# State of chunk 0 ahead of its scores, and nine of the last output tile's twelve matmuls ahead of the last product with values

## The chip, the cores and the metric

The kernel runs on one NeuronCore of a Trainium2 chip. What counts is the device time of one execution in microseconds (us); several runs are made, and their median is taken. Separate from these, one execution is recorded by the hardware profiler, and the traces below come from it.

The engines are named as in the profile: PE is the matrix engine (PEld its weight loads), DVE the vector engine, ACT the scalar engine, POOL GpSimd, SP the engine that issues most transfers. Each works off its own queue in order, and semaphores tie the queues together.

## What is computed

The input x has 4 rows of 512 tokens with 512 features. It is normalised to `xn`, and the output is x + attention(xn) + experts(xn). The expert part stands at the end of the kernel and isn't touched. The attention has 32 query heads in 8 groups, each group sharing one key and one value head, and works in chunks of 128 tokens. Cut to what matters here:

```
q, k, v = xn @ Wq.T, xn @ Wk.T, xn @ Wv.T         # q and k are then turned by rope
G       = cumsum(decay exponents) within a chunk
scores  = q_c @ k_c.T                             # 128 x 128 per head and chunk
y_intra = (scores * exp(G_i - G_j), causal) @ (v * dt)
cstate  = (k_c * exp(Glast - G)).T @ (v * dt)
state   = state * exp(Glast) + cstate             # carried from chunk to chunk
y_inter = (q_c * exp(G)) @ state before the chunk
y       = (y_intra + y_inter) / rms(...) * gnorm_w * silu(xn @ Wg.T)
out     = y @ Wo.T
```

## The kernel before

**Tiling and stages.** The kernel works in two halves of two rows each. A half has 16 steps, one for each head group `kv` and row `b` (row 0, then row 1). I number the 32 steps from 0 to 31, so even steps are row 0 and odd ones row 1; steps 0 and 16 open a half (`first` in the code). Between the halves and at the end stand flushes, the shared expert and the routed experts. Tiles are 128 x 512: four heads of 128.

Projections, output tiles and the products with values are made as three matmuls of split numbers (`mm3`, lines L1211 to L1213), so `project` is 12 matmuls and an output tile is 12 (3 for each of 4 heads). The scores (`SC`, L1344) and the chunk states (`CS`, L1354) are single fp32 matmuls, which the trace lists as 2 instructions each. The product with the carried state (`YE`, L1365) is 8 instructions.

**PE's queue in a step**, all written out by hand: projection of k; sums of squares of the step before (L1294); projection of v; wait for `roperd` 1; `proj_q(0)`; transposes of v (L1400); the scales of the step before, spread over the lanes (L1307); `proj_q(1)`; transposes of k (L1410); `proj_q(2)`, `proj_q(3)`; output tile 0 of the step before; `proj_g(0)`; wait for `rope` 5; scores of chunk 0. Then for each chunk c: its state (c < 3), `inter(c)` (c > 0), `proj_g(c + 1)`, `intra(c)`, the scores of chunk c + 1, and output tile c + 1 of the step before. Of output tile 3 the first two heads (six matmuls) follow the scores of chunk 3, and the other two stand at the end of the step, behind `intra(3)`. `intra(c)` is the product with values: `YI<-wfh,vh` and two more in the trace. In steps 0 and 16 there are no output tiles. The bank of each result is fixed: `PJ` two banks for projections, one each for `SC`, `TR`, `YI`, `YE`, `CS`, `OU`.

**What stands between scores and product.** DVE multiplies the scores with the decays (`weigh`, L1764) and makes the gate (`gated`, L1781); ACT makes the high part `wfh` (L1073); DVE makes the low part `wfl` (L1825), and `intra` waits for it (`wlo`).

**DVE's queue around the end of a step**: `y` of chunk 3 (L1856), `u` of chunks 0 to 2 (L1874), `late_acc(3)` (L1728, waits for output tile 3), `u` of chunk 3, the copy `hcoef` (L1770), then `rope(0)` of the next step: L1751, L1752, L1753, L1756. The end of L1753 is `roperd` 1, for which PE's `proj_q(0)` waits. Later `rope(4)` ends with `rope` 5, for which the scores of chunk 0 wait. Behind `wfl` of chunk 0 come `late_acc(0)`, the copy of the state (`st`, L1841), which the state of chunk 1 waits for, and `y` of chunk 0 (L1859).

**ACT and POOL there.** ACT squares y of chunk 3 (`square`, L1012) and then makes the high parts of two pieces of weights (`split_hi`, L862). In steps of row 1 these go to `woh`, which the last output tile reads, so ACT waits for that tile first (`before("oproj", 4)`). POOL makes the low parts of the same pieces (`split_lo`, L714), adds masks (`gm`, L744) and makes `zl`, the low part of the output tiles' input (L460). In the second half POOL also issues the scatter of the routing table, after the mask that follows `wfl` of chunk 0.

Of the kernel before, what the change touches and what calls it, by code (L numbers as in the profile page):

```python
# [18 lines left out]
HG = H // KV  # L19
# [33 lines left out]
def build(nc, x, order, wq, wg, wkv, wo, wlog, dtb, alog, gnw, rb, rbias, ws1, wm, brow, b1, b2, rtab, cos, sin,  # L53
          gdram, xnd, xts, coefd, rld, bdram, slotmap, part, osd, out):
    ctx = ExitStack()
    with ctx:
# [1151 lines left out]
        def _(pe):  # L1208
            def mm3(out_, a_hi, a_lo, b_hi, b_lo, first, last):

                nc.tensor.matmul(out_, a_hi, b_hi, start=first, stop=False)  # L1211
                nc.tensor.matmul(out_, a_hi, b_lo, start=False, stop=False)  # L1212
                return nc.tensor.matmul(out_, a_lo, b_hi, start=False, stop=last)  # L1213
# [56 lines left out]
            def turn_decays(r):  # L1270
                pe.wait_ge(gcum_made, r + 1)
                for i in range(2):
                    ins = nc.tensor.transpose(LG[r][:, i * P:(i + 1) * P], gcum[r][:, i * P:(i + 1) * P], ident[:])
                ins.then_inc(gtr, 1)

            def out_proj(at, c, heads=range(HG), hi=zh, lo=zl, bank=OU):

                if heads[0] == 0:
                    at.wait("zlo", c + 1)
                    if c == 0:  # L1280
                        at.before("accd", 4)
                    elif hi is zh:
                        at.wait("accd", c)
                for h in heads:
                    hs = slice(h * P, (h + 1) * P)
                    ins = mm3(bank[:], hi[:, hs], lo[:, hs], woh[:, h, :], wol[:, h, :], h == 0, h == HG - 1)
                if heads[-1] == HG - 1:
                    ins.then_inc(S["oproj"], 1)
# [21 lines left out]
            def step(half, kv, b, first=False):  # L1310
                        s = half * STEPS + kv * ROWS + b
                        at = At(pe, s, half)
# [18 lines left out]
                        def proj_g(j):  # L1331
                            hs = slice(j * P, (j + 1) * P)
                            project(j % 2, [wgh[:, k, hs] for k in range(KC)], [wgl[:, k, hs] for k in range(KC)])

                        def scores(c):

                            if c == 0:
                                at.before("wsc", 4)
                                if not first:
                                    at.wait("z", 4)  # L1340
                            else:
                                at.wait("wsc", c)
                            cs = slice(c * P, (c + 1) * P)
                            nc.tensor.matmul(SC[:].rearrange("p (h i) -> p h i", h=HG), kf[:, cs], qf[:, :, cs],  # L1344
                                             start=True, stop=True).then_inc(S["score"], 1)

                        def chunk_state(c):
                            at.wait("vw", c + 1)
                            if c == 0:
                                at.wait("kn", 1)  # L1350
                                at.before("stt", 3)
                            else:
                                at.wait("stt", c)
                            nc.tensor.matmul(CS[:], knf[:, c, :], vwf[:], start=True, stop=True).then_inc(S["cstate"], 1)  # L1354

                        def inter(c):
                            at.wait("stt", c)
                            if c == 1:
                                at.before("yt", 3)
                            else:  # L1360
                                at.wait("yt", c - 1)
                            cs = slice(c * P, (c + 1) * P)
                            for h in range(HG):
                                hs = slice(h * P, (h + 1) * P)
                                ins = nc.tensor.matmul(YE[:, hs], states[c - 1][:, hs], qf[:, h, cs], start=True,  # L1365
                                                       stop=True)
                            ins.then_inc(S["yinter"], 1)

                        def intra(c):
                            at.wait("wlo", c + 1)  # L1370
                            if c == 0:
                                at.wait("vlo", 1)
                                at.before("y", 4)
                            else:
                                at.wait("y", c)
                            cs = slice(c * P, (c + 1) * P)
                            mm3(YI[:], vh[:, cs], vl[:, cs], wfh[:], wfl[:], True, True).then_inc(S["yintra"], 1)
# [48 lines left out]
                        proj_g(0)  # L1426
                        if first and half == 0:
                            turn_decays(1)
                        at.wait("rope", 5)
                        scores(0)  # L1430
                        for c in range(NCH):
                            if c < 3:
                                chunk_state(c)
                            if c:
                                inter(c)
                            if c < 3:
                                if c == 0:
                                    at.wait("roperd", 5)
                                else:
                                    at.wait("gated", c)  # L1440
                                proj_g(c + 1)
                            intra(c)
                            if c < 3:
                                scores(c + 1)
                            if first:
                                continue
                            if c < 2:
                                out_proj(at, c + 1)
                            elif c == 2:
                                out_proj(at, 3, range(HG // 2))  # L1450

                        if not first:
                            out_proj(at, 3, range(HG // 2, HG))

            def attention(half):
                step(half, 0, 0, True)
                step(half, 0, 1)
                with pe.Fori(1, KV) as kv:
                    for b in range(ROWS):
                        step(half, kv, b)  # L1460
# [65 lines left out]
            at = At(pe, STEPS, 0)  # L1526
# [58 lines left out]
            at = At(pe, 2 * STEPS, 1)  # L1585
# [592 lines left out]
```

## Time and profile before

| | us |
|---|---|
| three runs | 2142.85, 2143.27, 2147.7 |
| their median | 2143.27 |
| the profiled execution | 2140.56 |
| its span in the trace | 2138.7 |
| PE busy | 2027.8 (95%) |
| DVE busy | 1632.4 (76%) |
| ACT busy | 1117.9 (52%) |
| POOL busy | 882.3 (41%) |
| PE's share of the chain that ended last | 87% |

The span runs from the first instruction to the last one of the profiled execution; its own time is 1.9 us longer. Durations of matmuls overlap in the trace, so I read a matmul's cost from the distance of starts, not from its listed length. Weight loads stand beside the matmuls and show only where they couldn't be made ahead. A gap of an engine is listed with the instruction that follows it and with what ended it; gaps under 0.15 us are not listed.

### The profile page before, as it was taken

What the parts mean: (1) busy time and instruction counts of PE and PEld (TensorE: products, weight loads), DVE (VectorE), ACT (ScalarE), POOL (GpSimd) and SP (SyncE); (2) the same over time, 40 slices, a digit from 0 to 9 for tenths busy, and PEclk for the clock granted to TensorE, in tenths of its full rate; (3) what the DMA queues carried; (4) which work ended last, traced back from release to release, by engine and by line L of the source; (5) the groups of instructions that cost most, each with busy time, mean ns of one, the idle gap of its engine ahead of it and who ended that gap; (6) DMA issues with size and microseconds to landing.
All of it is one profiled execution on the core that took longest, in us unless ns stands there. A gap on an engine that the chain in (4) does not pass through costs nothing.

```text
span 2138.7 us, 31966 instructions
## 1 busy us (share of the span) xinstructions
PE 2027.8 (95%) x9216; PEld 1501.7 (70%) x9216; DVE 1632.4 (76%) x2896; ACT 1117.9 (52%) x2347; POOL 882.3 (41%) x705
## 2 busy tenths in 40 slices
PE   5799999999999999999899999999999999999992
PEld 3577777777777777766677777777777777677771
DVE  5887777777777777767877777777777777648886
ACT  5455555555555555542454555555555454537881
POOL 2243434434343434343254444444444444435661
PEclk9899999999999999999999999999999999999996
DMA  6312121212121212135121212121212121218668
GB/s 246 105 56 56 47 59 48 59 49 59 44 64 38 69 36 69 38 93 183 40 70 40 69 39 69 39 69 39 68 36 68 39 65 38 79 65 307 213 215 318
DMA packets 147515, 182.05 MB, mean 85 GB/s; under 512 B 12935, under 2 KB 89319, under 8 KB 147454
## 3 DMA queue, kind: packets, MB, share of 16 engines
q1 hardware_dynamic: 137310, 155.52, 24.9%
q0 software_dynamic: 8704, 25.21, 3.3%
q10 hardware_dynamic: 1440, 0.58, 0.1%
q8 instruction: 29, 0.48, 0.1%
q14 instruction: 32, 0.26, 0.0%
HBM read 152.90 MB, written 28.37 MB: 85 GB/s over the span
## 4 chain that ended last, share of the span: by engine, by line
PE 87%; DVE 6%; ACT 2%; issue 2%; DMA 2%; POOL 1%; ACTq 0%; SPq 0%; DVEq 0%; POOLq 0%
PE PJ L1211 14%; PE PJ L1213 14%; PE PJ L1212 14%; PE SC L1344 5%; PE OU L1211 5%; PE OU L1212 5%; PE OU L1213 5%; PE CS L1354 4%; PE YE L1365 3%; PE YI L1211 2%; DVE gm L1764 2%; PE OU L1307 2%; PE YI L1212 2%; PE YI L1213 2%; PE TR L1294 1%
## 5 line engine op out<-in xcount | busy, mean ns | idle before, releaser
L460 POOL TENSOR_TENSOR zl<-yb,zh 128x512 fp32r<-128x512 f32 x122 | 158.0, 1295 | 350.1 <-ACT zh L960 349.9
L744 POOL TENSOR_TENSOR gm<-gbc,amask 128x512 f32<-128x512 f32 x128 | 180.0, 1406 | 172.2 <-DVE wfl L1825 156.7
L1211 PE MATMUL OU<-woh,zh 128*128 128x512 f32 x488 | 226.6, 464 | 1.3 <-POOL zl L460 1.3
L1211 PE MATMUL PJ<-xnh,wqh 128*128 128x512 f32 x544 | 221.8, 408 | 4.5 <-DVE t L1753 2.7
L1211 PE MATMUL PJ<-xnh,wgh 128*128 128x512 f32 x512 | 221.4, 432 | 2.9 <-issue 2.9
L1213 PE MATMUL PJ<-xnh,wql 128*128 128x512 f32 x544 | 213.5, 393 | 0.0
L1212 PE MATMUL PJ<-xnl,wqh 128*128 128x512 f32 x544 | 213.3, 392 | 0.0
L960 ACT ACTIVATE zh<-yb 128x512 fp32r<-128x512 f32 x122 | 76.6, 628 | 249.2 <-PE OU L1213 180.8
L1213 PE MATMUL PJ<-xnh,wgl 128*128 128x512 f32 x512 | 203.5, 397 | 0.0
L1212 PE MATMUL PJ<-xnl,wgh 128*128 128x512 f32 x512 | 203.0, 397 | 0.0
L1856 DVE TENSOR_TENSOR yb<-YI,yb 128x512 f32<-128x512 f32 x96 | 66.4, 692 | 175.2 <-PE YI L1213 175.0
L1213 PE MATMUL OU<-woh,zl 128*128 128x512 f32 x488 | 191.4, 392 | 0.0
L1212 PE MATMUL OU<-wol,zh 128*128 128x512 f32 x488 | 191.3, 392 | 0.0
L1764 DVE SCALAR_TENSOR_TENSOR gm<-SC,hcoef,gm 128x128 f32<-128x128 f32 x512 | 144.2, 344 | 57.8 <-PE SC L1344 57.8
L714 POOL TENSOR_TENSOR wol<-stage,woh 128x512 fp32r<-128x512 f32 x64 | 98.9, 1555 | 166.2 <-ACT woh L862 166.2
L979 ACT ACTIVATE gm<-gm,hcoef 128x128 f32<-128x128 f32 x512 | 162.1, 388 | 2.5 <-POOL gm L744 2.5
L1751 DVE TENSOR_TENSOR t<-PJ,cosb 128x512 f32<-128x512 f32 x160 | 109.6, 685 | 70.5 <-PE PJ L1213 59.8
L714 POOL TENSOR_TENSOR wgl<-stage,wgh 128x512 fp32r<-128x512 f32 (+1 forms) x72 | 110.9, 1552 | 123.9 <-ACT wgh L862 123.9
L1007 ACT ACTIVATE gate<-PJ 128x512 f32<-128x512 f32 x128 | 75.6, 590 | 140.8 <-PE PJ L1213 140.7
L993 ACT ACTIVATE vwh_f<-vf,hcoef 128x128 f32<-128x128 f32 x384 | 121.9, 388 | 51.0 <-PE CS L1354 51.0
L1756 DVE TENSOR_TENSOR qh_f<-t,qh_f 128x512 f32<-128x512 f32 x128 | 144.8, 1131 | 4.4
L1211 PEld LDWEIGHTS PJ<-xnh,wqh 128*128 128x128 f32 x544 | 102.3, 188 | 54.4 <-issue 24.4
(544 smaller groups left out, 5339.7 us busy)
## 6 DMA issues: line engine op xcount, KB each, us to landing
gbc<-decay_exponents SPq DMA_DIRECT2D x128, 256.0 KB, 4.8
stage<-in_wq SPq DMA_DIRECT2D x72, 256.0 KB, 4.1
stage<-in_wg SPq DMA_DIRECT2D x64, 256.0 KB, 2.6
stage<-in_wo SPq DMA_DIRECT2D x64, 256.0 KB, 2.6
gbc<-in_wm SPq DMA_DIRECT2D x48, 256.0 KB, 3.2
stage<-in_wkv SPq DMA_DIRECT2D x34, 256.0 KB, 2.6
experts<-in_wm SPq DMA_DIRECT2D x16, 512.0 KB, 6.5
experts<-expert_rows SPq DMA_DIRECT2D x16, 512.0 KB, 13.1
```

The source lines that it names most:

```text
L460: nc.gpsimd.tensor_tensor(lo[:], yb[:, c, :], hi[:].bitcast(F32), ALU.subtract).then_inc(S["zlo"], 1)
L714: g.tensor_tensor(lo_out, stage[:, n[1], 0:lo_out.shape[-1]], hi_out.bitcast(F32), ALU.subtract).then_inc(wsplit_lo, 1)
L744: g.tensor_tensor(gm[:, c % 2, :].rearrange("p (h i) -> p h i", h=HG), gbc[:, c % 2, :].rearrange("p (h i) -> p h i", h=HG), amask[:].unsq ...
L979: ins = a.activation(gv, gv, ACT.Exp, bias=head(0, c, h))
L993: ins = a.activation(vwf[:, h * P:(h + 1) * P], vf[:, c * P:(c + 1) * P], ACT.Copy, scale=head(2, c, h))
L1211: nc.tensor.matmul(out_, a_hi, b_hi, start=first, stop=False)
L1212: nc.tensor.matmul(out_, a_hi, b_lo, start=False, stop=False)
L1213: return nc.tensor.matmul(out_, a_lo, b_hi, start=False, stop=last)
L1344: nc.tensor.matmul(SC[:].rearrange("p (h i) -> p h i", h=HG), kf[:, cs], qf[:, :, cs], start=True, stop=True).then_inc(S["score"], 1)
L1751: v.tensor_tensor(t1[:], PJ[bank][:], cosb[:], ALU.mult)
L1756: v.tensor_tensor(turned, t1[:], turned, ALU.add).then_inc(S["rope"], 1)
L1764: ins = v.scalar_tensor_tensor(gm[:, c % 2, hs], SC[:, hs], head(1, c, h), gm[:, c % 2, hs], ALU.mult, ALU.mult)
```

## The change

Two edits, both in PE's queue. The state of chunk 0 moves ahead of the wait for `rope` 5 and of the scores of chunk 0. Of output tile 3, three heads (nine matmuls) instead of two stand ahead of `inter(3)` and `intra(3)`, and one head (three matmuls) behind them.

```diff
@@ -1426,10 +1426,11 @@
                         proj_g(0)
                         if first and half == 0:
                             turn_decays(1)
+                        chunk_state(0)
                         at.wait("rope", 5)
                         scores(0)
                         for c in range(NCH):
-                            if c < 3:
+                            if 0 < c < 3:
                                 chunk_state(c)
                             if c:
                                 inter(c)
@@ -1447,10 +1448,10 @@
                             if c < 2:
                                 out_proj(at, c + 1)
                             elif c == 2:
-                                out_proj(at, 3, range(HG // 2))
+                                out_proj(at, 3, range(HG - 1))
 
                         if not first:
-                            out_proj(at, 3, range(HG // 2, HG))
+                            out_proj(at, 3, range(HG - 1, HG))
```

`HG` is 4.

## Rows read from the trace of the kernel before

**Rows 1.** the page: chain that ended last, share of the span by engine
```profile
PE 87%; DVE 6%; ACT 2%; issue 2%; DMA 2%; POOL 1%; ACTq 0%; SPq 0%; DVEq 0%; POOLq 0%
```

**Rows 2.** waits of PE: total us, times, longest us
```profile
PE YI L1211 <- DVE wfl L1825: 13.0, 32, 1.7
...
PE OU L1307 <- issue: 7.5, 2, 3.8
...
PE PJ L1211 <- DVE t L1753: 2.7, 2, 1.8
...
PE CS L1354 <- DVE st L1841: 2.5, 1, 2.5
...
PE OU L1211 <- POOL zl L460: 1.3, 1, 1.3
```

**Rows 3.** timeline, PE, step 18, chunk 3: start, duration, instruction, [idle]
```profile
1145.32 1.02 PE L1344 MATMUL SC<-qh_f,t 128*128 128x512 f32 x2
...
1147.57 1.06 PE L1365 MATMUL YE<-qh_f,stl_f 128*128 128x128 f32 x8
1148.95 0.53 PE L1211 MATMUL YI<-wfh,vh 128*128 128x512 f32 x1 [0.32 <-DVE wfl L1825]
1149.31 0.40 PE L1212 MATMUL YI<-wfl,vh 128*128 128x512 f32 x1
```

**Rows 4.** timeline, DVE, end of step 18, start of 19
```profile
1148.20 0.69 DVE L1825 TENSOR_TENSOR wfl<-gm,wfh 128x512 fp32r<-128x512 f32 x1
...
1149.98 0.69 DVE L1856 TENSOR_TENSOR yb<-YI,yb 128x512 f32<-128x512 f32 x1 [0.48 <-PE YI L1213]
...
1154.10 1.27 DVE L1770 COPY hcoef<-coef 128x64 f32 x1
...
1157.09 0.68 DVE L1753 TENSOR_TENSOR t<-PJ,sinb 64x512 f32<-64x512 f32 x1
```

**Rows 5.** timeline, PE, first matmuls of proj_q(0) in step 19
```profile
1157.92 0.41 PE L1211 MATMUL PJ<-xnh,wqh 128*128 128x512 f32 x1
1158.17 0.40 PE L1212 MATMUL PJ<-xnl,wqh 128*128 128x512 f32 x1
```

**Rows 6.** timeline, PE, from the scores of chunk 0 of step 19
```profile
1176.27 0.40 PE L1213 MATMUL PJ<-xnh,wgl 128*128 128x512 f32 x1
...
1177.53 1.02 PE L1354 MATMUL CS<-vwh_f,knh_f 128*128 128x512 f32 x2
...
1178.62 0.39 PE L1212 MATMUL PJ<-xnl,wgh 128*128 128x512 f32 x1
...
1181.18 0.39 PE L1211 MATMUL YI<-wfh,vh 128*128 128x512 f32 x1
```

**Rows 7.** timeline, PE, step 18, after the state of chunk 2
```profile
1140.94 1.05 PE L1365 MATMUL YE<-qh_f,sth_f 128*128 128x128 f32 x8
1141.75 0.48 PE L1211 MATMUL PJ<-xnh,wgh 128*128 128x512 f32 x1
1142.06 0.39 PE L1212 MATMUL PJ<-xnl,wgh 128*128 128x512 f32 x1
```

**Rows 8.** timeline, ACT and POOL, into step 19 (weight pieces)
```profile
1151.50 1.16 ACT L862 ACTIVATE woh<-stage 128x512 fp32r<-128x512 f32 x2 [0.16 <-PE OU L1213]
...
1152.21 3.10 POOL L714 TENSOR_TENSOR wol<-stage,woh 128x512 fp32r<-128x512 f32 x2 [9.89 <-ACT woh L862]
```

**Rows 9.** timeline, DVE, the same copy into step 17
```profile
1043.69 0.18 DVE L1770 COPY hcoef<-coef 128x64 f32<-128x64 f32 x1
```

**Rows 10.** timeline, PE, around the scores of chunk 0 of step 18
```profile
1121.92 0.40 PE L1213 MATMUL PJ<-xnh,wgl 128*128 128x512 f32 x1
...
1124.35 0.39 PE L1212 MATMUL PJ<-xnl,wgh 128*128 128x512 f32 x1
```

**Rows 11.** timeline, POOL, step 19, behind wfl of chunk 0
```profile
1180.33 1.30 POOL L744 TENSOR_TENSOR gm<-gbc,amask 128x512 f32<-128x512 f32 x1 [4.36 <-DVE wfl L1825]
```

**Rows 12.** one stretch: length, busy PE, PEld, DVE, ACT, POOL, granted clock, DMA, GB/s
```profile
1047.00:1050.30 3.30, 3.30 (x10) 2.53 (x9) 1.32 (x2) 0.00 (x0) 3.10 (x3) 0.50 0.33 90
```


## The prediction

> **What bounds the kernel now.** The page first: PE is the chain's engine almost throughout, so a change is worth what it does to the moments at which PE waits [rows 1]. The list of waits then says where these are in the 32 steps: once per step at the first product with values of a chunk, held by DVE's low part `wfl` (13.0 us over 32; two of them long, 1.7, so 30 of some 0.32); almost never at the first matmul of `proj_q(0)` (two waits over 32 steps, 1.8 and 0.9) [rows 2]. The timeline of one step boundary shows both places, and they are tied to each other. `intra(3)` starts at 1148.95, 0.06 after `wfl` ended (1148.20 + 0.69) [rows 3, 4]. From its end DVE runs without a pause through `y`, three `u`, `late_acc(3)`, the fourth `u`, `hcoef` and `rope(0)`: 1149.98 to 1157.77, 7.79 us [rows 4]. `proj_q(0)` waits for that rope's reads (`roperd` 1) and starts at 1157.92, 0.15 after them [rows 5]; a wait that PE feels starts 0.05 to 0.06 after its releaser, so PE has only 0.09 us in hand there. It is one of 28 boundaries of this kind; the same distance is 0.10 to 0.15 at all of them. PE's queue between the two points (6 output matmuls, 24 of the next projection, the sums of squares) and DVE's chain are thus equally long today.
>
> **The change, part by part.** It removes and adds no instruction, DMA or wait; it reorders PE's queue. Steps are numbered 0 to 31; 0 and 16 have no output tiles, so the second edit acts in 30.
>
> Part 1, three more matmuls ahead of `intra(3)`. A fast matmul of 512 columns takes 0.23 (1178.62 to 1181.18 holds 11: 0.233 each) [rows 6], so three are 0.69. Today the 8 `YE` matmuls start at 1147.57 and the product 1.38 later; where nothing is waited for, the 8 take 0.81 (1140.94 to 1141.75) [rows 3, 7]. So 0.57 of idle is filled. Starting after a wait also costs 0.36 to the second matmul (1148.95 to 1149.31), after unhindered `YE` 0.31 (1141.75 to 1142.06) [rows 3, 7]: 0.05 more. The second matmul of the product moves from 1149.31 to 1147.57 + 0.69 + 0.81 + 0.31 = 1149.38: 0.07 later (0.09 where the first pitch is 0.34; I take 0.08). PE for itself gains 0.69 - 0.07 = 0.62 per step by then.
>
> Where that gain goes: DVE's 7.79 us begin with the end of `intra(3)`, so they end 0.08 later than today, while PE reaches `proj_q(0)` 0.62 earlier. Its releaser is then last by far: PE stands there about 0.6 us (0.5 to 0.7), starts at 1157.77 + 0.08 + 0.05 and pays the pitch after a wait, 0.36 instead of today's 0.25 (1157.92 to 1158.17) [rows 5]. Second matmul: 1158.26 against 1158.17, so 0.08 (0.0 to 0.15) of loss per step in place of a gain of 0.62. The two waits of today's list at this place fit: the shorter, 0.9, stands after step 0, which has no output matmul behind its product at all and whose DVE chain lacks `late_acc`.
>
> What could shorten DVE's chain: `hcoef` moves 64 elements, yet takes 1.27, and ends 0.06 after POOL's pair of weight subtractions (1152.21 + 3.10) [rows 4, 8]; the same copy with POOL idle took 0.18 [rows 9]. So POOL's pair sets part of the chain. It follows ACT's copies, which in odd boundaries wait for the last output tile, 0.16 of idle [rows 8]; that tile now lands 0.6 earlier, so the pair could begin up to 0.15 earlier in 14 steps, at most 2 us in all. I take nothing, since `square(3)`, 0.08 later, stands ahead of the copies. The Trainium skill, page "SBUF — State Buffer", section "SBUF: two separate sides", says that the pair of ports of DVE and GpSimd is an exclusive lock and the loser blocks for the whole instruction; the trace agrees (1.27 against 0.18). By that rule alone those 2 us would be gained, within the range below.
>
> Part 2, `chunk_state(0)` ahead of `scores(0)`. Its inputs are long there; the wait for `rope` 5 then has 0.86 of matmul as cover. From the last gate matmul to the second of the next projection is 2.35 us in odd steps (1176.27 to 1178.62) and 2.43 in even ones (1121.92 to 1124.35) [rows 6, 10]. Unhindered: 0.23, two pairs at 0.86 (1177.53 to 1178.62 less 0.23) and 0.23, together 2.18. Gain 0.17 and 0.25, on PE's path.
>
> Its price: the scores end 0.86 less that gain later, 0.61 to 0.69, and `intra(0)` waits for what follows from them. From the start of unhindered scores to the end of `wfl` is 3.57 (1145.32 to 1148.89) [rows 3, 4], plus 0.05 is 3.62. PE gets there after 0.86 + 2.79 (1178.39 to 1181.18) = 3.65 [rows 6]. The cover that was 0.9 is gone; 0.03 is left, too little to load the product's weights ahead, so most of the 0.11 to 0.13 of a start after a wait shows. I take 0.09 (bounds 0 and 0.20).
>
> Behind the scores on DVE stand `wfl`, `late_acc(0)`, the state copy and `y(0)`; they move by 0.6, into DVE's own idle time. Two places have none: in step 16 the state copy already holds PE for 2.5, and in step 17 the split of `zl` on POOL for 1.3, behind the scatter [rows 2]; I take 0.6 and 0.7 of loss. After steps 15 and 31 PE runs into the waits for the scales (7.5 in two) [rows 2], so nothing of Part 1 is kept there either.
>
> Sum: 14 even steps x (-0.25 + 0.09 + 0.08) = -1.1; the odd ones x (-0.17 + 0.09 + 0.08) = 0; steps 16 and 17 +1.3; +0.2 us. The profiled execution took 2140.56 (span 2138.7 and 1.9 around it), so 2140.8; the median of the runs lies 2.7 above it: 2143.5.
>
> **Rivals.** (1) The gain stays: DVE's chain has slack or closes up as PE comes earlier. For it: PE bounds nearly everything; hcoef's 1.1 us is another engine's doing. Against it: the chain has no pause, and 0.09 in hand. Then 28 x 0.62 = 17.4 and 28 x (0.21 - 0.09) = 3.4, 2143.3 - 21 = 2122.
> (2) Slower: `intra(0)` becomes a real wait. Its place is DVE's `wfl(0)`, now 0.6 later; if a POOL instruction stands in its way, it is held for part of 1.3 us, say 0.65, in 30 steps: +20, 2163. It decides from where scores to `wfl` take over 3.65; each 0.1 us more costs 3 us, and 0.2 passes 0.3%. Against it: POOL is idle before it for 4.4 us and its next instruction waits for `wfl` itself [rows 11].
> (3) Slower: the clock. After the 1.8 us wait the granted clock fell to 0.50, the 1.2 GHz level, from 1047.0 to 1050.3 [rows 2, 12]; a fall costs 1.6 us. If 0.6 of idle per step brought it about, +48, 2191. Against it: one wait of 0.9 and one of 1.3 were followed by none. The page "TensorE: Matmul & The Clock Gate" of the Trainium skill, section "HAM oscillation — how this bites in real kernels", tells of such falls once in each round of a loop.
> That the change doesn't do what it says I leave out: three heads are nine matmuls, and the last head's carry the count.
>
> **How the numbers follow.** Forecast 0.78, (1) 0.10, (2) 0.08, (3) 0.04. A measurement of this kernel tells about 0.3%, 6.4 us, from no change. Best bounds together (no loss at either product, POOL's 2 us) give -0.25 x 30 = -7.5, so 2136; the worst (0.20 and 0.15 against 0.17) +6, and the runs scatter up to 4.4 above their median: 2151. The forecast's own case passes 0.3% downward with 0.02 and upward with 0.01. Faster 0.12, same 0.75, slower 0.13.
>
> **What would show it.** Right: no wait left at `intra(3)`; about 28 waits of 0.5 to 0.7 before `proj_q(0)`, for DVE's `t` of L1753; steps of 54.2 to 54.4 us as now; `intra(0)` 0.05 to 0.1 after its `wfl`. Wrong: `proj_q(0)` without waits and steps of some 53.6 (rival 1); waits over 0.2 at `intra(0)` (rival 2); more stretches at 0.50 than now (rival 3). The sum falls if DVE's 7.79 us change by over 0.2, which POOL's pair could do.

## The result and the profile after

The changed kernel took 2154.4 us, median of 13 runs (2147.95 to 2166.62), beside 2143.32 for the kernel before (13 runs, 2139.98 to 2148.61). The ratio is 1.0052, 95% interval 1.0033 to 1.0071: slower, where 2143.5 and a range up to 2151 were forecast. The 13 runs fall into two groups: seven from 2147.95 to 2154.4 us with a mean granted clock of 0.978 to 0.982, and six from 2158.44 to 2166.62 with 0.972 to 0.975. The profiled execution is the slowest of all, 2166.62 us (span 2164.9), against 2140.56 for the profiled one of before. So two amounts have to be explained: some 7 us that the first group has too (its median is 2150.31, against 2143.32), and some 8 to 16 more in the six others.

The waits of PE after (total us, times, longest). L1754, L1826, L1842 and L1899 are L1753, L1825, L1841 and L1898 of before.

```profile
PE PJ L1211 <- DVE t L1754: 17.9, 30, 1.9
...
PE OU L1307 <- issue: 9.1, 2, 4.6
PE YI L1211 <- DVE wfl L1826: 3.4, 2, 1.7
PE CS L1354 <- DVE st L1842: 3.2, 1, 3.2
...
PE YI L1211 <- DVE gm L1899: 2.0, 1, 2.0
PE OU L1211 <- POOL zl L460: 2.0, 1, 2.0
```

Beside [rows 2]: the 30 short waits at `intra(3)` are gone (13.0 us in 32 became 3.4 in two), and 28 new ones stand at `proj_q(0)` (2.7 us in two became 17.9 in 30). Two waits of the second half grew, for the state (2.5 to 3.2) and for `zl` (1.3 to 2.0). The page's chain shows the same shift, from 87% PE and 6% DVE [rows 1] to

```profile
PE 79%; DVE 13%; issue 3%; DMA 2%; ACT 1%; POOL 1%; DVEq 0%; SPq 0%; ACTq 0%; POOLq 0%
```

**The boundary of steps 18 and 19**, timeline of PE, then of DVE, then of POOL (start, duration, instruction, idle before it). They answer to [rows 3], [rows 4], [rows 5] and [rows 8].

```profile
1156.97 1.05 PE L1365 MATMUL YE<-qh_f,stl_f 128*128 128x128 f32 x8
1157.78 0.48 PE L1211 MATMUL YI<-wfh,vh 128*128 128x512 f32 x1
1158.09 0.40 PE L1212 MATMUL YI<-wfl,vh 128*128 128x512 f32 x1
...
1166.71 0.50 PE L1211 MATMUL PJ<-xnh,wqh 128*128 128x512 f32 x1 [0.54 <-DVE t L1754]
1167.05 0.39 PE L1212 MATMUL PJ<-xnl,wqh 128*128 128x512 f32 x1
```

```profile
1156.90 0.69 DVE L1826 TENSOR_TENSOR wfl<-gm,wfh 128x512 fp32r<-128x512 f32 x1
1158.06 0.69 DVE L1853 TENSOR_TENSOR yb<-YE,yb 128x512 f32<-128x512 f32 x1 [0.46 <-PE YE L1365]
1158.85 0.69 DVE L1857 TENSOR_TENSOR yb<-YI,yb 128x512 f32<-128x512 f32 x1
1159.46 1.89 DVE L1875 TENSOR_TENSOR yb<-yb,gate 128x512 f32<-128x512 f32 x3
1161.26 0.68 DVE L1729 TENSOR_TENSOR acc<-acc,OU 128x512 f32<-128x512 f32 x1
...
1162.97 1.27 DVE L1771 COPY hcoef<-coef 128x64 f32 x1
...
1165.97 0.68 DVE L1754 TENSOR_TENSOR t<-PJ,sinb 64x512 f32<-64x512 f32 x1
```

```profile
1160.81 3.39 POOL L714 TENSOR_TENSOR wol<-stage,woh 128x512 fp32r<-128x512 f32 x2 [9.78 <-ACT woh L862]
```

`intra(3)` no longer waits. DVE's chain from `y` to the end of `roperd` is 1158.85 to 1166.65, 7.80 us, as long as before (7.79), and PE starts 0.06 after it. The gain of Part 1 is eaten there, as forecast.

The scores of chunk 0 of step 19, timeline of PE, answer to [rows 6]:

```profile
1185.17 0.39 PE L1213 MATMUL PJ<-xnh,wgl 128*128 128x512 f32 x1
...
1187.35 0.39 PE L1212 MATMUL PJ<-xnl,wgh 128*128 128x512 f32 x1
...
1189.89 0.49 PE L1211 MATMUL YI<-wfh,vh 128*128 128x512 f32 x1
1190.22 0.40 PE L1212 MATMUL YI<-wfl,vh 128*128 128x512 f32 x1
```

From the last gate matmul to the second of the next projection it is now 2.18 us; `intra(0)` starts 0.06 after DVE's `wfl` (1189.14 + 0.69), and its second matmul comes 0.33 behind its first.

**Where the time went, by stages.** I read off the timelines when PE starts the second matmul of `proj_q(0)` in steps 1, 15, 16, 17, 18 and 31; the table gives the us between these points, each from the one profiled execution of a kernel (the other kernels are introduced below).

| kernel | 1 to 15 | 15 to 16 | 16 to 17 | 17 to 18 | 18 to 31 | 31 to the end |
|---|---|---|---|---|---|---|
| before | 760.12 | 110.93 | 52.73 | 57.40 | 706.09 | 328.86 |
| after | 761.32 | 112.25 | 55.58 | 58.24 | 707.11 | 345.12 |
| p1_only | 763.22 | 111.67 | 52.73 | 57.57 | 708.74 | 330.51 |
| p2_only | 758.56 | 111.86 | 55.32 | 58.03 | 704.33 | 328.18 |
| p2_not_16_17 | 757.97 | 112.08 | 52.64 | 55.71 | 703.84 | 345.77 |
| b_pool_later | 756.62 | 111.74 | 52.69 | 55.70 | 702.43 | 333.27 |
| pool_later | 749.72 | 111.81 | 53.08 | 58.92 | 696.16 | 343.15 |
| best3 | 749.01 | 111.70 | 53.07 | 56.68 | 695.93 | 329.18 |

After less before: 1.2 and 1.0 in the ordinary steps (0.08 a step), 1.3 at the flush, 2.9 and 0.8 in steps 16 and 17, together 7.2 us; and 16.3 us in the last stage, whose code the change doesn't touch. (The rest, 2.6 us, lies ahead of step 1, where the profiled executions of this study differ by up to 4.0 us without a pattern.)

**The 16 us.** In the shared experts of the second half stands one PE wait of 1.99 us for the hidden block's last product; it is in the trace of before too, at 1899.9. After it the clock fell in this execution. Windows of after (length, busy PE, PEld, DVE, ACT, POOL, granted clock, DMA share, GB/s), with the timeline's row of the wait ahead of them:

```profile
1911.67 0.50 PE L1211 MATMUL YI<-wqh,kh 128*128 128x512 f32 x1 [1.99 <-DVE gm L1899]
```

```profile
1909.00:1913.20 4.20, 2.21 (x13) 1.49 (x11) 2.25 (x4) 2.66 (x6) 0.84 (x1) 1.00 0.00 0
1913.20:1947.30 34.10, 33.98 (x83) 21.83 (x83) 10.19 (x17) 3.10 (x8) 2.36 (x3) 0.50 0.12 39
```

1.5 us behind the wait PE goes to 1.2 GHz and stays there for 34.1 us, though it is busy for 33.98 of them. In the trace of before the same 50 us run at full clock behind the same wait:

```profile
1899.90:1950.00 50.10, 46.51 (x239) 32.93 (x239) 33.21 (x59) 25.73 (x52) 16.07 (x15) 1.00 0.53 179
```

### The profile page after: what moved, and what is told of

Read it like the earlier page. It is cut to its first block, busy times and chain, and to the rows that moved or that the text cites. A ratio compares the mean times of both kernels' runs of the same rounds, so it can differ in the third digit from the quotient of the medians.

```text
span 2164.9 us, 31966 instructions
## 1 busy us (share of the span) xinstructions
PE 2043.3 (94%) x9216; PEld 1511.4 (70%) x9216; DVE 1629.7 (75%) x2896; ACT 1114.3 (51%) x2347; POOL 885.3 (41%) x705
## 4 chain that ended last, share of the span: by engine, by line
PE 79%; DVE 13%; issue 3%; DMA 2%; ACT 1%; POOL 1%; DVEq 0%; SPq 0%; ACTq 0%; POOLq 0%
PE PJ L1211 12%; PE PJ L1213 11%; PE PJ L1212 11%; PE OU L1213 5%; PE OU L1212 5%; PE OU L1211 5%; PE SC L1344 5%; PE YE L1365 4%; PE CS L1354 4%; DVE yb L1875 3%; PE YI L1211 2%; DVE hcoef L1771 2%; PE OU L1307 2%; PE YI L1212 1%; PE YI L1213 1%
## 5 line engine op out<-in xcount | busy, mean ns | idle before, releaser
L1211 PE MATMUL PJ<-xnh,wqh 128*128 128x512 f32 x544 | 223.7, 411 | 19.7 <-DVE t L1754 17.9
```

## Experiments

The kernels ran on three chips. "The stretch" below means this long time at half clock in the shared experts. (The last 40 us or so of every kernel stand at 0.50 as well; TensorE has next to nothing left to do there, 0.17 us of work from 2100 to 2138 in before.) In the profiled executions it is seen directly: those with it have a mean granted clock of 0.972 to 0.977, those without 0.979 to 0.983. In runs without a trace I take 0.977 or less as its sign. Shorter falls stay above that bound: the profiled execution of b_again, at 0.980, has one of 10.2 us in the same stage. A ratio is to the kernel before on the same chip, with its 95% interval.

### The same programs again, and each part alone

b_again and a_again are the kernels before and after, built anew.

> The kernel before, unchanged, to see how its own times and granted clocks scatter. Theory A (chance of the clock): the long stretch at half clock in the shared and routed experts comes by where each run's waits happen to fall, in any kernel; then some of these runs show a mean clock of 0.972 to 0.978 and take over 2152 us. Theory B (the change brings the clock down more often): all of these runs keep 0.981 or more and stay within 2140 to 2149 us. By the account of steps, both: 54.25 and 54.33 us for odd and even steps, as in the profile before.

> The changed kernel, unchanged, beside the one before on the same chip. Theory A: the same scatter as of the kernel before, shifted by 5 to 8 us; the time at a clock of 0.982 is 2148. Theory B: most runs between 0.972 and 0.978 and over 2152 us. Both: about 28 waits of 0.65 us before the first matmul of proj_q(0), steps of 54.38.

Measured: b_again 2144.11 us (1.0008, 0.9998 to 1.0019; 11 runs, one with the stretch), a_again 2149.75 (1.0036, 1.0023 to 1.0049; 6 runs, one with the stretch, 2162.59). The stages of a_again up to step 31 agree with those of after within 0.2 us. The 7 us are repeatable (a_again less b_again in these stages: 7.2); the stretch comes and goes with the run, not with the build. The kernel before has it too, but seldom: 4 of its 88 runs of known clock (these 11 and those beside the other kernels), against 7 of 19 of the changed kernel. So the change makes it more frequent; why is open. In a_again it is as long as in after:

```profile
1910.70:1944.80 34.10, 33.97 (x83) 21.80 (x83) 10.21 (x17) 3.11 (x8) 2.38 (x3) 0.50 0.14 39
```

p1_only has the nine and three matmuls alone:

```diff
-                                out_proj(at, 3, range(HG // 2))
+                                out_proj(at, 3, range(HG - 1))
...
-                            out_proj(at, 3, range(HG // 2, HG))
+                            out_proj(at, 3, range(HG - 1, HG))
```

> Only the second edit: nine matmuls of the last output tile ahead of the last product with values, three behind it; the state of chunk 0 stays behind its scores. The account of steps says: from the scores of chunk 3 to the product 0.10 us longer, from there to proj_q(0) 0.10 longer (it now waits for DVE), the wait at the scores of chunk 0 stays. So 54.5 us per step, 0.2 over before, +6 us in all: ratio 1.003. Rival: the loss of the change comes from the other edit, then this one is level (1.000).

p2_only has the state of chunk 0 first, alone:

```diff
+                        chunk_state(0)
                         at.wait("rope", 5)
                         scores(0)
                         for c in range(NCH):
-                            if c < 3:
+                            if 0 < c < 3:
```

> Only the first edit: the state of chunk 0 ahead of its scores; six matmuls of the last output tile ahead and six behind. The account of steps says: 0.25 (even) or 0.17 (odd) gained at the scores, 0.10 lost at the first product with values, so 54.2 us per step, -3 us over 28 steps, and up to 3 us lost in steps 16 and 17, where DVE and POOL hang on the scores of chunk 0: ratio 0.999 to 1.001. Rival: the later scores are what costs the 11 us; then this one takes 5 us or more over before (1.0025 or more).

Measured: p1_only 2151.44 us (1.0056, 1.0035 to 1.0077; 7 runs, two with the stretch), p2_only 2144.32 (1.0003, 0.9989 to 1.0017; 11 runs, none with it). From step 18 to 31 Part 1 costs 2.65 us, 0.20 a step, and Part 2 gains 1.76, 0.14 a step; together they cost 1.0, so they nearly add up. Steps 16 and 17 are untouched by Part 1 (52.73, 57.57) and carry the loss in p2_only (55.32, 58.03). The waits of p1_only:

```profile
PE PJ L1211 <- DVE t L1753: 17.9, 30, 1.9
...
PE OU L1307 <- issue: 9.1, 2, 4.6
...
PE YI L1211 <- DVE wfl L1825: 3.4, 2, 1.7
...
PE CS L1354 <- DVE st L1841: 2.5, 1, 2.5
...
PE OU L1211 <- POOL zl L460: 1.2, 1, 1.2
```

and those of p2_only:

```profile
PE YI L1211 <- DVE wfl L1826: 13.0, 32, 1.7
...
PE OU L1307 <- issue: 7.5, 2, 3.8
PE CS L1354 <- DVE st L1842: 3.2, 1, 3.2
...
PE PJ L1211 <- DVE t L1754: 2.7, 2, 1.9
...
PE OU L1211 <- POOL zl L460: 2.0, 1, 2.0
```

Each new wait belongs to one part: the 17.9 at `proj_q(0)` to Part 1, the growth of `st` and `zl` to Part 2.

### Steps 16 and 17

p2_not_16_17 is p2_only, but steps 16 and 17 keep the old order:

```diff
-                        chunk_state(0)
+                        late = half == 1 and type(kv) is int and kv == 0
+                        if not late:
+                            chunk_state(0)
...
-                            if 0 < c < 3:
+                            if 0 < c < 3 or c == 0 and late:
```

> The first edit alone, except in steps 16 and 17, where the state of chunk 0 stays behind its scores. The first edit gained 3.4 us in the other steps and lost 3.3 in these two, so this takes 3.4 us less than before: ratio 0.9984, fastest runs at 2137. Rival: the loss in 16 and 17 has another cause (the clock's phase), then it stays and the ratio is 1.000.

Measured: 2147.6 us (1.0016, 0.9996 to 1.0036), and its 12 runs are of two kinds, six of 2133.82 to 2144.2 and six of 2151.0 to 2154.89 with the stretch. The six without the stretch have a median of 2139.7, 1.9 under the 2141.55 of the kernel before beside them, where the expectation has 3.4. The two steps fell from 55.32 and 58.03 to 52.64 and 55.71, 5.0 us. The waits explain 1.5 of that (`st` 3.2 to 2.5, `zl` 2.0 to 1.2). The rest is the clock. Against before p2_only had lost 3.2 in them, where I had counted 1.3; the other 1.8 lie in step 17, where before pays for its own fall of 3.4 us [rows 12] (57.40) and p2_not_16_17, in the same order, has none. In before the short fall of step 16 stood ahead of the wait for the state, which hid what it cost (52.73, against 52.64 without a fall); with the state first a fall of 6.8 us begins in that wait, 1.0 us ahead of its end, and most of it is paid. The window of before, the one of after, and the same place in p2_not_16_17, where there is none:

```profile
1009.40:1012.80 3.40, 3.40 (x10) 2.39 (x9) 3.02 (x5) 0.00 (x0) 0.22 (x1) 0.50 1.05 406
```

```profile
1025.80:1032.40 6.60, 5.70 (x16) 4.22 (x17) 6.39 (x16) 3.65 (x10) 1.59 (x1) 0.50 0.15 36
```

```profile
1020.00:1030.00 10.00, 9.56 (x45) 7.18 (x46) 9.61 (x24) 7.08 (x18) 1.61 (x1) 1.00 0.15 42
```

In step 17 p2_only has a fall of 3.4 us at the longer wait for `zl` (1085.0), in place of the one of before behind the 1.8 us wait; p2_not_16_17 has neither.

The other kernels with the state first in these steps have the same waits and the falls elsewhere. pool_later and late_acc_moved, both introduced below, have none in step 16 (53.08 and 53.25) and two of 3.4 us in step 17 (58.92 and 59.82); last_six has one in step 16 (54.01) and two in step 17 (59.75). So the longer wait costs 0.7 by itself, a fall of 3.4 us that isn't hidden up to 1.7 more, and the wait alone doesn't decide where a fall comes: no fall in pool_later around its wait of 3.2 us.

```profile
1003.00:1030.00 27.00, 22.08 (x100) 15.84 (x102) 24.14 (x54) 14.14 (x34) 3.15 (x2) 1.00 0.13 32
```

### The flush

last_six has both parts, but in the last step of each half six matmuls ahead of the product and six behind it, as before (`out_proj(at, 3, range(HG // 2 if last else HG - 1))` and its counterpart; for this PE's code of the last head group is written out behind the loop).

> The changed kernel, but six and six matmuls in the last step of each half (15 and 31), for which PE's code of head group 7 is written out. Theory A (the extra length of PE's wait before the spread of the scales, 4.6 instead of 3.8 us, makes the clock fall longer there and brings the long stretch at half clock in the shared expert): no run of five over 2155 us or under a clock of 0.978; the median 1 to 2 us under the changed kernel's fastest group, about 2147. Rival B (the long stretch comes by chance or from elsewhere): a third of the runs at 0.972 to 0.977 and 2158 to 2166 us.

Measured: 2152.44 us (1.0042, 1.0027 to 1.0057; 7 runs, none with the stretch). The wait for the scales went back from 9.1 to 7.5, as it should, yet steps 15 to 16 took 112.23, as in after (112.25). So the order in the last step isn't what costs 1.3 there. That no run has the stretch doesn't show that the wait for the scales brings it on: p2_not_16_17 has that wait at its old 3.7 and the stretch in half of its runs. What goes with the 1.3 us is again the clock: in before 3.4 us at 0.50, in after 6.8.

```profile
941.10:944.50 3.40, 3.40 (x14) 1.94 (x7) 2.31 (x4) 1.47 (x3) 0.82 (x1) 0.50 0.01 2
```

```profile
943.80:950.60 6.80, 6.10 (x18) 3.76 (x19) 2.72 (x4) 3.69 (x7) 2.47 (x2) 0.50 0.00 1
```

3.4 us more at half clock cost up to 1.7. Every kernel here whose code differs from before has the longer fall there and 111.7 to 112.4, those with neither part too (b_pool_later 111.74). That the shift in time alone decides it is the reading that fits; no run isolates it.

### What sets DVE's chain

late_acc_moved is the changed kernel with `late_acc(3)` (0.6 us of the chain) moved behind `rope(0)` and `v_rows` of the next step (in the last step of a half, to the flush).

```diff
                             rope(0, 0)
                             v_rows()
+                            if type(kv) is not int:
+                                late_acc(At(dve, s - 1, half), 3, b)
...
-                            if c == 3:
-                                if not first:
-                                    late_acc(at, 3, 1 - b)
```

> The changed kernel, with DVE's 0.6 us late_acc(3) moved from ahead of the fourth u to behind rope(0) of the next step. If the chain is a plain sum of DVE's own instructions, it gets 0.6 shorter, the wait before proj_q(0) falls from 0.7 to 0.1 and steps to 53.8 us (-16 us). If the end of POOL's pair sets it (the port pair of DVE and GpSimd as one lock), hcoef is held until the same moment and steps stay within 0.15 us of 54.4.

Measured: 2151.83 us (1.0046, 1.0025 to 1.0066; 6 runs, one with the stretch), waits and ordinary steps (54.38) as in after. Taking 0.6 us of work off the chain gave nothing, so it isn't a plain sum of DVE's own instructions. Its timeline of DVE says why:

```profile
1158.36 0.69 DVE L1859 TENSOR_TENSOR yb<-YI,yb 128x512 f32<-128x512 f32 x1
1158.96 3.58 DVE L1874 TENSOR_TENSOR yb<-yb,gate 128x512 f32<-128x512 f32 x4
1162.47 1.27 DVE L1771 COPY hcoef<-coef 128x64 f32 x1
```

The four `u` in a row now take 3.58; three of them 0.6 each, as in after, and the fourth 1.78 instead of 1.19. `hcoef` ends as far behind `y` as before: 5.38 us from the start of `y` here, 5.39 in after, and in before, after and here 0.05 us behind POOL's pair. The chain is held by its fourth `u` and its copy, which read and write SBUF beside POOL's pair; `late_acc(3)`, which reads PSUM, takes its usual 0.68 beside the same pair.

pool_later is the changed kernel with one move on ACT: the two high parts of weights, on which POOL's pair waits, behind `rms_batch`.

```diff
-                                weight_hi(0)
-                                weight_hi(1)
                                 if not first:
                                     rms_batch(at, half)
+                                weight_hi(0)
+                                weight_hi(1)
```

> The changed kernel, with one move on ACT: the first two pieces of weights of a step are split behind the scales of the step before, not ahead of them, so POOL's pair of subtractions no longer runs beside DVE's end of step. Theory A (DVE's chain from y to rope(0), held up by POOL's pair, is what ate the gain of the nine matmuls): the copy hcoef takes 0.2 instead of 1.3 us and the chain 6.1 to 6.6 us instead of 7.8; the waits before proj_q(0) are gone, steps of 53.6 to 53.7 us, 28 x 0.7 = 20 us less than the changed kernel: ratio to before 0.994 (2130 us). Rival B (the chain is not POOL's doing, or the weights now come too late for the last output tile's successor): steps of 54.4 or more.

Measured: 2126.03 us (0.994, 0.9918 to 0.9961; 7 runs, three with the stretch; the four others 2124.58 to 2126.03). DVE and POOL at the same boundary:

```profile
1143.69 0.68 DVE L1729 TENSOR_TENSOR acc<-acc,OU 128x512 f32<-128x512 f32 x1
1144.29 0.68 DVE L1875 TENSOR_TENSOR yb<-yb,gate 128x512 f32<-128x512 f32 x1
1144.89 0.19 DVE L1771 COPY hcoef<-coef 128x64 f32 x1
...
1146.81 0.68 DVE L1754 TENSOR_TENSOR t<-PJ,sinb 64x512 f32<-64x512 f32 x1
```

```profile
1150.27 2.52 POOL L714 TENSOR_TENSOR wol<-stage,woh 128x512 fp32r<-128x512 f32 x2 [16.82 <-ACT woh L862]
```

With the pair 3 us behind the chain, the copy takes 0.19 instead of 1.27, the chain 6.21 instead of 7.80, and `roperd` ends at 1147.49: Theory A holds. PE reaches `proj_q(0)` at 1148.43, 0.94 later, and waits no more. A step is 53.55 us, 0.84 less than in after, and no wait of PE over 0.15 us is left in the ordinary ones.

b_pool_later is the kernel before with this move and neither part of the change.

> The kernel before with the one move on ScalarE that gave pool_later its gain: the two weight roundings of the next step behind rms_batch, so that GpSimd's pair of subtractions starts later and no longer stands beside VectorE's copies. Neither part of the change is in it. My theory: TensorE in the kernel before doesn't wait for VectorE at the boundary of the steps (its waits per step are 0.25 us at the scores and 0.32 us at intra(3)), so a shorter chain on VectorE gives nothing: steps stay at 54.2 to 54.4 us, ratio 0.998 to 1.001, 2140 to 2145 us. Then the 0.75 us a step of pool_later belong to the nine matmuls together with the move. Rival: the move helps by itself (VectorE's shorter chain, or GpSimd's later weights, lie on the path of the kernel before too): steps near 53.6 us and 2126 us, as in pool_later, and the change adds nothing to it.

Measured: 2133.08 us (0.9956, 0.9936 to 0.9976; 5 runs). My theory on record (no gain without the change) fell; so did its rival, that the move gives all by itself. It gives 0.28 a step (706.09 to 702.43 over 13 steps), though the waits at `intra(3)` are all there (13.0 in 32) as before. The gain lies at the scores of chunk 0, in the place where Part 2 has its own. In before, the last instruction of `rope` stood beside a `zl` of POOL and took 1.59, in every ordinary step; the scores began 0.06 after its end:

```profile
1174.92 1.59 DVE L1756 TENSOR_TENSOR qh_f<-t,qh_f 128x512 f32<-128x512 f32 x1
```

```profile
1174.68 1.29 POOL L460 TENSOR_TENSOR zl<-yb,zh 128x512 fp32r<-128x512 f32 x1 [4.69 <-ACT zh L960]
```

```profile
1176.57 1.13 PE L1344 MATMUL SC<-qh_f,t 128*128 128x512 f32 x2
```

In b_pool_later rope ends earlier against PE, the same instruction takes 0.69 and is nearly through when `zl` starts (1169.39), and the scores come 1.40 after its end:

```profile
1169.12 0.69 DVE L1756 TENSOR_TENSOR qh_f<-t,qh_f 128x512 f32<-128x512 f32 x1
```

```profile
1171.21 1.02 PE L1344 MATMUL SC<-qh_f,t 128*128 128x512 f32 x2
```

Now the four corners can be set side by side, in us a step (mean of steps 18 to 30): before 54.31; change 54.39; move alone 54.03; move and change 53.55. The change costs 0.08 with POOL's pair in its old place and gains 0.48 with it out of the way.

### What sets the stretch off

no_wait is the changed kernel without the wait of 1.99 us. TensorE waited ahead of `shared_down(1, 0)` for a hidden block that only `shared_down(1, 1)` reads. DVE's additions are spread so that the wait doesn't come back two tiles later.

```diff
-            pe.wait_ge(u_mul, u_count(1, 3))
...
             h_mul(1, 3)
+            add_shared(1, 0, (0,))
             x_low(0)
+            add_shared(1, 0, (1,))
             x_low(1)
+            add_shared(1, 0, (2,))
             w3_low(0)
-            add_shared(1, 0)
+            add_shared(1, 0, (3,))
```

> The changed kernel with TensorE's wait of 1.99 us taken out of the shared experts of the second pass. It waits there for VectorE's last product of the hidden block (h_mul(1, 3)), though the first four output tiles of shared_down(1, 0) read hidden blocks 0 and 1 alone. The wait before shared_down(1, 0) goes (shared_down(1, 1) still waits for its own block), and VectorE adds the tiles in between its splits, so that the wait doesn't turn up two tiles later. Theory: the long stretch at half clock (34.1 us from 1913.2 us on in the changed kernel, 34.1 from 1910.7 in its second build) is set off by this single pause after 340 us of dense work; without it no run has the stretch. Then the runs lie close together: those of the changed kernel without the stretch gave 2148.0 to 2151.5 us at a granted clock of 0.978 or more, less the 1.99 us of the wait, so 2145 to 2150, median near 2147, and none above 2153; trace with no fall over 10.2 us. Rival (the stretch comes from what the kernel has drawn up to there, whatever pause follows): the stretch stays in about half of the runs, wherever the next short pause is, median near 2152, single runs above 2158.

Measured: 2147.48 us (1.0029, 1.0015 to 1.0043), 7 runs from 2145.91 to 2150.89, none with the stretch, the longest fall between step 17 and the last 40 us one of 6.8 us. That is within the range of the prediction. Seven runs without it could be chance where the changed kernel (after and a_again) had it in 7 of 19; last_six, which keeps the wait, had it in 0 of 7 as well. So the wait was also taken out of the kernel that has the stretch most often, p2_not_16_17 (the expectation counts 7 of 12; by the bound above it is 6), with that kernel itself, built again, beside it.

> The kernel with the state of chunk 0 first except in steps 16 and 17 and without the nine matmuls (p2_not_16_17), which had the long stretch at half clock in 7 of its 12 runs (2147.6 to 2154.89 us at a granted clock of 0.972 to 0.976, the other five from 2133.82 us on), now without TensorE's wait of 1.99 us ahead of shared_down(1, 0), as in no_wait. Theory (that pause sets the stretch off): no run has it, granted clock 0.980 or more in every run, times 2132 to 2141 us, median near 2137. Rival (the stretch comes whatever pause follows the dense stage): about half of the runs still have it, 2147 us and more.

> p2_not_16_17 built again and run on the same chip as p2x_no_wait, to tell the chip from the edit. Both theories: some 4 to 8 of 12 runs at 2147 us or more with a granted clock below 0.977, the others 2134 to 2141 us. Should no run of this one have the stretch, the comparison on this chip says nothing on the wait.

Measured: p2x_no_wait 2137.43 us (0.9965, 0.9949 to 0.9982), 11 runs from 2134.35 to 2140.74, none with the stretch. p2x_again 2145.82 (1.0001, 0.9974 to 1.0027), 12 runs, six of 2136.08 to 2140.81 and six of 2150.83 to 2155.23 with it. With the wait 12 of 24, without it 0 of 11, and 0 of 7 in no_wait: the rival, that the stretch comes whatever pause follows, falls, and that the wait sets it off is what fits best. In every trace with the stretch it begins 0.8 to 1.5 us behind this wait. It isn't shown beyond that, since the edit also moves DVE's additions and shifts what follows in time, and a shift alone may take the stretch away: p2_only, with the same wait, had it in none of 11. Nor is the wait sufficient: half of the runs of a program that has it, and the profiled one of p2x_again among them, are without the stretch.

Apart from that the 2 us of the wait themselves brought nothing: from step 31 to the end p2x_no_wait takes 328.91 and p2x_again's profiled execution, which has no stretch, 329.05. From 1896 to 1930 TensorE does 2.0 us more work, and the stage ends no earlier; its waits for the experts' DMAs grow from 1.6 to 2.7 us in all.

### Put together

best1 is pool_later with the old order in steps 16 and 17; best3 is best1 without the wait.

> The kernel with ScalarE's two weight roundings behind rms_batch (pool_later), and the state of chunk 0 behind the scores again in steps 16 and 17, where the trace showed that it costs 2.85 and 0.84 us because TensorE there waits for VectorE's state and the scores used to lie under that wait. Theory: it gains these 3.3 to 3.7 us against pool_later and nothing else: fastest run near 2121 us against 2124.58, the stretch from the start of step 16 to step 18 (53.08 and 58.92 us in pool_later) near 50.5 and 57.8. Rival (the losses of steps 16 and 17 come from the shifted arrival of VectorE and not from the order of state and scores): no change against pool_later, 2124.6 at its fastest.

> All three together: weight roundings behind rms_batch, no state first in steps 16 and 17, and no TensorE wait ahead of shared_down(1, 0). Theory: best1 less 1.99 us for the wait, near 2119 to 2121 us, 0.989 of the kernel before, and no run with the long stretch at half clock, so none above 2127. Rival: the stretch is independent of that wait: runs up to 2133 us as in pool_later (2136.77 its slowest).

Measured: best1 2121.53 us (0.990, 0.9881 to 0.992; 4 runs, 2116.99 to 2124.44), best3 2119.45 (0.9898, 0.9883 to 0.9914; 4 runs, 2117.92 to 2121.06), the kernel before on this chip 2141.51. The price that I gave for steps 16 and 17 in best1 was only half right: step 17 fell from 58.92 to 56.70, but step 16 was 53.08 in pool_later already, without the loss I wanted back, and came to 53.86. The clock explains it: step 16 has no fall in pool_later and one of 3.4 us in best1 (1005.0), step 17 two in pool_later and one in best1. best1 and best3 aren't told apart by these runs, and since best1, with the wait, has the stretch in none of its 4 runs either, best3 says nothing on the wait. best3 beats both kernels, by 22 us the one before.

## Why the prediction was wrong, point by point

In short: where the gain of Part 1 goes and what Part 2 gains were right. What failed is the sum. It put nothing for the clock, and the runs show it in step 16 (2.85 us lost instead of 0.6), at the flush (1.3) and in the last stage (16 us, in 7 of 19 runs); and it took 0.08 a step for a price that is 0.20.

- **Part 1, the gain at `intra(3)` and where it goes: right.** No wait is left there, 28 new ones are at `proj_q(0)`, the idle time plus the weight load it exposes make 0.94 from the last matmul ahead (1165.77) to the first behind the wait, 0.71 over the usual 0.23. DVE's chain kept its 7.8 us.
- **Part 1, its price of 0.08 a step: mis-sized; p1_only shows 0.20.** One half is the product, `intra(3)` 0.10 instead of 0.08. The other half I missed at the head of the chain. I let DVE's 7.79 begin 0.67 after the product's second matmul, as today ([rows 3, 4], 1149.31 to 1149.98). After, it is 0.76 (1158.09 to 1158.85), because a second releaser had become last: the half of `y` from `YE` waits for `inter(3)`, which now ends 0.69 later, starts at 1158.06 and runs to 1158.75. The distance is 0.65 to 0.67 in steps 18 to 30 of before and 0.76 in all of them in after and p1_only. The step that says "DVE's 7.79 us begin with the end of `intra(3)`" fails there.
- **Part 2, gain of 0.25 and 0.17 at the scores, 0.09 lost at `intra(0)`: right.** From the last gate matmul to the second of the next projection is 2.18 at all steps, `intra(0)` comes 0.09 later, and p2_only gains 0.14 a step where the terms give 0.12. The cause of the gain was left unasked: it was a `rope` instruction of DVE blocked by POOL.
- **Steps 16 and 17, 0.6 + 0.7: the mechanism right, the sum too small by 2.4 us.** The waits grew by 0.7 and 0.7. Step 17 came out near its price, 0.84 against 0.7, though by luck: a paid fall of 3.4 us stands there in both kernels, in different places. Step 16 lost 2.85 instead of 0.6. What failed is that I priced a longer wait by its length: a fall that was free ahead of the wait became a longer one that is paid. I had the row of one paid fall [rows 12] and its price of 1.6, and used it only for the rival of 28 falls, not for the two places where a wait was going to grow. The 0.7 alone is what a later kernel without a fall in step 16 lost (53.25 in late_acc_moved).
- **Flushes, nothing kept: right, and 1.3 more lost.** A fall of 3.4 us became one of 6.8. Not foreseen.
- **The sum.** Forecast +0.2, found +7.2 in the stages up to step 31: 3.3 more than forecast from the ordinary steps (+0.08 each instead of -0.04), 2.4 from steps 16 and 17, 1.3 from the flush. The forecast's sign for ordinary steps hung on 0.04 a step, less than the terms were known to. The range has a slip as well: 2143.5 with 6 and 4.4 added is 2153.9, not 2151. And the chain called without a pause has one, 0.32 us of DVE behind `hcoef`, in both kernels.
- **The stretch: outside of every rival, and at nothing in the sum.** Rival (3) had the clock falling in each step because of a new wait. None of the 28 new waits brought a fall. What came was an old wait, untouched and behind the last of the steps, after which TensorE lost 16 us in a part of the runs. The range ended at 2151; the median of the runs, 2154.4, lies beyond it because of this: the seven runs without the stretch have 2150.31, already 6.8 over the forecast but inside the range.
- **Rival (1), the gain stays: fell for the changed kernel and holds for pool_later.** I gave "hcoef's 1.1 us is another engine's doing" as what speaks for it. It is what decides: with POOL's pair away a step takes 0.76 less than before, of which 0.28 come without the change.
- **The Trainium skill's exclusive lock** ("SBUF — State Buffer", section "SBUF: two separate sides"): I weighed it at 2 us at most. The runs agree with the rule and not with my weight. The 64-element copy takes 1.27 beside POOL's pair and 0.19 without it, a `rope` instruction 1.59 and 0.69, and moving the pair is worth some 24 us to the changed kernel (a_again 2149.75, pool_later 2126.03).
- **The section "HAM oscillation — how this bites in real kernels"** of the page "TensorE: Matmul & The Clock Gate" of the Trainium skill tells of falls that follow a wait for data and last a short stretch each. The traces agree with the first in part: a fall comes at the 1.97 us wait for `zl` in after, and none at those of 2.47 and 1.87 us in p2_not_16_17. With the second they don't: 34.1 us behind a wait of 1.99.

## What to carry to other kernels

Before TensorE's queue is reordered, look for the instructions of DVE that are many times longer than their size asks (a 64-element copy of 1.27 us), and move what POOL does beside them; here that decided whether the same reordering lost 0.08 us a step or gained 0.48. When a wait goes, follow every input of the next chain, not only the one that is last today. And in a kernel that keeps TensorE busy for hundreds of us, try a build without a single wait of 2 us even where its own time is won back by nobody: here 11 to 16 us of clock were lost behind one in part of the runs, and in none of 22 runs of the three kernels without it.

## What the runs showed of the hardware that I had not expected

- One wait of 1.99 us in otherwise dense work was followed by 27.3 us (pool_later), 30.7 (p2_not_16_17) or 34.1 us (after, a_again) at 0.50 of the clock, with TensorE busy throughout. In before and p2x_again the same wait was followed by no fall in the profiled execution. In pool_later:

```profile
1883.30:1910.60 27.30, 27.30 (x55) 15.74 (x53) 6.71 (x10) 1.33 (x3) 3.12 (x3) 0.50 0.16 49
```

- Whether it comes differs from run to run of one program and from program to program with the same code around it: 0 of 11 in p2_only, 6 of 12 in p2_not_16_17 and again 6 of 12 when that was built anew; the two programs differ only in steps 16 and 17. What in the timing decides it was not tried.
- 28 waits of 0.5 us in 28 steps of 54 us brought no fall.
- Work that DVE does from PSUM can be taken off a chain beside a POOL pair without any gain, because the SBUF instructions that move up stand beside the pair for longer (late_acc_moved: 5.38 us from `y` to the end of the copy against 5.39, a `u` of 1.78 against 1.19).
- A fall of the clock costs by where it stands: in step 16 nothing ahead of a wait for DVE (52.73 against 52.64 without one), in step 17 1.7 us for 3.4 us at 0.50 where no such wait follows (57.40 against 55.71).
